# Attention with routed experts: q and k projected head-dimension-major and stacked by DMA through DRAM

**Profile.** How to read it: one execution, slowest core, us unless ns; L and a number is a source line. 1 busy time by engine, 2 the same in 40 slices (tenths; PEclk the granted TensorE clock), 3 DMA queues, 4 the chain that set the end, 5 groups by cost and what they waited for, 6 DMA issues and landing times.

```text
span 912.6 us, 20511 instructions
## 1 busy us (share of the span) xinstructions
PE 796.4 (87%) x5830; PEld 613.4 (67%) x5831; DVE 540.6 (59%) x1575; ACT 435.2 (48%) x800; POOL 389.7 (43%) x421
## 2 busy tenths in 40 slices
PE   3799998988989999999863089999999999999995
PEld 2567666666666766666532078888888888888884
DVE  5677887988999988989779422223232223232231
ACT  2476765767766767767582032222232322232321
POOL 3222243444443444444236424454454444454552
PEclk9899999999999999999975589999999999999998
DMA  4014245011111011111106013233233223233332
GB/s 167 22 61 135 76 129 151 26 48 48 58 58 58 24 58 36 57 58 35 37 24 207 7 33 56 47 53 52 46 49 54 47 47 57 46 50 54 46 52 30
DMA packets 59355, 54.86 MB, mean 60 GB/s; under 512 B 17232, under 2 KB 52816, under 8 KB 59312
## 3 DMA queue, kind: packets, MB, share of 16 engines
q1 hardware_dynamic: 43344, 35.62, 12.8%
q0 software_dynamic: 15680, 18.69, 12.6%
q10 hardware_dynamic: 288, 0.00, 0.0%
HBM read 35.73 MB, written 18.29 MB: 59 GB/s over the span
## 4 chain that ended last, share of the span: by engine, by line
PE 56%; DVE 17%; issue 14%; POOL 5%; DMA 4%; ACT 3%; DVEq 1%; POOLq 0%; SPq 0%; ACTq 0%
PE bank L1389 22%; PE bank L1399 13%; DVE maxes L974 4%; PE bank L1207 4%; PE bank L1185 3%; PE bank L1408 3%; PE bank L1192 3%; PE bank L1222 2%; PE bank L1251 2%; POOL expert_rows L563 2%; DMA work<-max_t 2%; PE bank L1375 2%; DVE work L1046 2%; POOL work L529 1%; ACT work L647 1%
## 5 line engine op out<-in xcount | busy, mean ns | idle before, releaser
L587 POOL DMA_INDIRECT out_rows<-y_sb,row_info x71 | 112.4, 1583 | 182.5 <-DVE y_sb L1143 177.2
L690 ACT ACTIVATE work<-bank 128x512 f32<-128x512 f32 x256 | 149.8, 594 | 78.9 <-PE bank L1251 74.8
L974 DVE TENSOR_REDUCE maxes<-bank 128x2 f32<-128x512 f32 x256 | 171.7, 682 | 23.7 <-PE bank L1222 21.0
L1136 DVE TENSOR_TENSOR hid<-silu,bank 128x512 f32<-128x512 f32 x71 | 48.8, 688 | 202.6 <-PE bank L1389 202.6
L1399 PE MATMUL bank<-w_dn,hid_t 128*128 x568 | 134.4, 380 | 0.8 <-ACT hid_t L757 0.8
L1389 PE MATMUL bank<-hi,rows_hi 128*128 x284 | 118.8, 418 | 6.1 <-issue 5.1
L1222 PE MATMUL bank<-work 96*128 96x256 bf16 x512 | 100.2, 278 | 17.7 <-DVE maxes L974 15.9
L1389 PE MATMUL bank<-hi,rows_lo 128*128 x284 | 112.7, 397 | 0.0
L1251 PE MATMUL bank<-work 98*128 98x256 bf16 x512 | 102.3, 283 | 11.2 <-DMA work<-max_t 7.3
L1389 PE MATMUL bank<-w_lo,rows_hi 128*128 x284 | 111.3, 392 | 0.0
L1399 PEld LDWEIGHTS bank<-w_dn,hid_t 128*128 128x128 f32 x568 | 102.5, 190 | 11.9 <-issue 1.0
(11 more groups left out here) (143 smaller groups left out, 1231.2 us busy)
## 6 DMA issues: line engine op xcount, KB each, us to landing
work<-in_x SPq DMA_DIRECT2D x32, 256.0 KB, 2.9
work<-in_ctx_t SPq DMA_DIRECT2D x16, 256.0 KB, 3.0
w_gu<-in_w_gate SPq DMA_DIRECT2D x4, 1024.0 KB, 6.5
w_gu<-in_w_up SPq DMA_DIRECT2D x4, 1024.0 KB, 9.8
out_rows<-work SPq DMA_DIRECT2D x16, 256.0 KB, 2.2
normed_rows<-work SPq DMA_DIRECT2D x16, 256.0 KB, 2.2
w_dn<-in_w_down SPq DMA_DIRECT2D x4, 1024.0 KB, 9.5
row_info<-expert_rows SPq DMA_DIRECT2D x71, 1.0 KB, 1.7
```

The lines of the kernel that those rows point to most:

```text
L587: nc.gpsimd.indirect_dma_start(out=out[:, :], out_offset=bass.IndirectOffsetOnAxis(ap=row_info[w][:, 0:1].bitcast(U32), axis=0), in_=y_sb[ ...
L690: nc.scalar.activation(probs[h % NPROB], st_bank[h % 2][:, :], ACT.Exp, scale=float(HD) ** -0.5).then_inc(exp_done, 1)
L974: nc.vector.tensor_reduce(maxes[:, v // 8, (v // 4) % 2, 2 * (v % 4):2 * (v % 4) + 2], s_bank[v % 2][:, :].rearrange("p (h s) -> p h s", h ...
```

**Timings so far.**

- median of 3 runs: 921.15 us (920.84 to 926.28)
- profiled execution, span: 912.6 us
- TensorE busy: 796.4 us (87%)
- VectorE busy: 540.6 us (59%)
- ScalarE busy: 435.2 us (48%)
- GpSimd busy: 389.7 us (43%)
- DMA moved: 54.86 MB, mean 60 GB/s

**Task.**

```python
def xattn(q, k, v, Wq, bq, Wk, bk, Wv, bv):            # per sequence: 256 x 256
    qp = einsum('bsd,ed->bse', q, Wq) + bq             # kp, vp alike
    # split in 16 heads of 16 features
    score = einsum('bhqd,bhkd->bhqk', qp, kp) / sqrt(16)
    out = einsum('bhqk,bhkd->bhqd', softmax(score), vp)
    return out.transpose(0, 2, 1, 3).reshape(B, S, 256)
x = x + tanh(g_xattn) * xattn(layernorm(x), ctx, ctx, ...)
x = x + tanh(g_ffn) * ffn(layernorm(x), ...)           # router, top 2 of 8 experts, silu(gate) * up, down
```

**Change tried.** The projection is turned round: the weights are reordered on ScalarE at the start, so that q and k come out with head dimension on the partitions (partition = feature * 8 + head pair, free = 2 heads x 256 tokens). The parts are cut there. The sync engine writes them to a DRAM tensor in the six slots (1.57 MB per element for q and k together, in pieces of 1 KB) and reads them back as stacked rows in two halves of heads. The transposes, their copies and the replication on VectorE are gone. The layer norm of an element moves one step earlier (e+3), and the pipeline starts one step earlier; loads and slots are reordered.

```diff
+        stacked = [[nc.dram_tensor(f"stacked_{'qk'[t]}{k}", [KROWS, H * S], BF16, kind="Internal").ap()
+                    for t in range(2)] for k in range(2)]
...
-            for c in range(-2, FIRST):
+            for c in range(-3, FIRST):
...
+            def spread_out(el):
+                k = el.turn()
+                if el.second():
+                    sp.wait_ge(qk_in[0][k], el.to(-2).landed(32))
+                    sp.wait_ge(qk_in[1][k], el.to(-2).landed(32))
+                sp.wait_ge(part2, el.count(2, 2))
+                sp.wait_ge(part3, el.count(2, 2))
+                for t in range(2):
+                    rows = stacked[k][t].rearrange("(r d) (h s) -> (d h) r s", r=SLOTS, h=H // CHUNK)
+                    for r0, n, of in (((0, 3, 0), (3, 2, 1), (5, 1, 2)), ((0, 3, None), (3, 2, None), (5, 1, None)))[t]:
+                        source = (parts[:, t, 0:n, :] if of is None else
+                                  parts[:, t, of:of + 1, :].to_broadcast([P, n, CHUNK * S]))
+                        sp.dma_start(rows[:, r0:r0 + n, :], source).then_inc(split_out[k], 16)
+            def stacked_in(el, half):
+                k = el.turn()
+                if half == 0:
+                    sp.wait_ge(split_out[k], el.landed(16 * SLOTS))
+                if el.after_first(H, HALF * (half + 1) - 2 * H):
+                    sp.wait_ge(st_ps, el.count(H, HALF * (half + 1) - 2 * H))
+                heads = slice(HALF * half, HALF * (half + 1))
+                for t, to in enumerate((q_st, k_st)):
+                    sp.dma_start(to[k][0:KROWS, heads, :],
+                                 stacked[k][t].rearrange("r (h s) -> r h s", h=H)[:, heads, :]
+                                 ).then_inc(qk_in[half][k], 16)
             def one(step):
+                if nxt.live():
+                    stacked_in(nxt, 1)
...
                     max_rows(step, 1)
+                if prep.live():
+                    spread_out(prep)
+                if lead.live() and lead.c >= 2:
+                    load_ctx(lead)
                 if post.live():
...
                     sp.dma_start(token_tiles(out, post), x1[k]).then_inc(x1_out[k], 16)
+                if prep.live():
+                    stacked_in(prep, 0)
+                if post.live():
                     sp.wait_ge(xn_ready, post.count(QT, QT))
                     sp.dma_start(token_tiles(normed, post), xn[k]).then_inc(xn_out[k], 16)
                 if nxt.live():
                     max_rows(nxt, 0)
+                if isinstance(step.i, int) and step.c in (0, 1, 2, 3, B - 4, B - 3):
+                    for n in {0: (0,), 1: (1,), 2: (2,), 3: (3,), B - 4: (4, 5), B - 3: (6, 7)}[step.c]:
...
+                    residue(0)
+                    residue(1)
+                    third(0)
+                    third(1)
...
+                    nc.scalar.copy(parts[:, j, 0, :], qkf[j]).then_inc(part1, 1)
...
+                    nc.scalar.copy(parts[:, j, 1, :], rest[j]).then_inc(part2, 1)
-            def stack_out(n):
...
...
-            def replicate(el, j):
-            def stack_out(n):
...
...
-                def stack(n, t):
+                def project_heads(t, of, to):
+                    for c in range(CHUNK):
+                        for dt in range(DT):
+                            i = nc.tensor.matmul(to[:, c * S:(c + 1) * S], w_qk[t][:, dt, c, :], of[:, dt, :],
+                                                 start=dt == 0, stop=dt == DT - 1)
+                    i.then_inc(proj_ps, 1)
...
```

More of the change, by code:

```diff
@@ L43 @@
 QT = S // P
-PARTS = 6
-KROWS = PARTS * HD
+SLOTS = 6
+SPLIT = 3
+KROWS = SLOTS * HD
+CHUNK = 2
 MROWS = 2
@@ L194, in program @@
         xhat_t = take(DT * S).rearrange("p (t s) -> p t s", t=DT)
[L195 to L199, removed]
+        qkf = [take(CHUNK * S) for _ in range(2)]
+        rest = [take(CHUNK * S) for _ in range(2)]
+        parts = take(SPLIT * CHUNK * S).bitcast(BF16).rearrange("p (t r s) -> p t r s", t=2, r=SPLIT)
+        w_qk = [take(DT * D).rearrange("p (t c e) -> p t c e", t=DT, c=CHUNK) for _ in range(2)]
+        wv_sb = take(DT * D).rearrange("p (t d) -> p t d", t=DT)
         assert at[0] == PART
[L202 to L205, removed]
+        w_raw = [take(DT * D).rearrange("p (t d) -> p t d", t=DT) for _ in range(2)]
+        bqk = take(2 * CHUNK).rearrange("p (t c) -> p t c", t=2)
         bv_sb = take(D)
@@ L354, in _, with load_x @@
         def _(sp):
[L355 to L359, removed]
+            def load_x(el):
+                k = el.turn()
+                if el.second():
+                    sp.wait_ge(xhat_ready, el.count(QT, -QT))
                     sp.sem_inc(sp_went_on, 1)
-                sp.dma_start(xin[k], token_tiles(x_rows, step)).then_inc(x_in[k], 16)
-                if step.second():
-                    sp.wait_ge(v_ps, step.count(QT, -QT))
+                sp.dma_start(xin[k], token_tiles(x_rows, el)).then_inc(x_in[k], 16)
@@ L364, in load, with load_ctx @@
+            def load_ctx(el):
+                k = el.turn()
+                if el.second():
+                    sp.wait_ge(v_ps, el.count(QT, -QT))
                     sp.sem_inc(sp_went_on, 1)
-                sp.dma_start(ctx_sb[k], ctx_t[:, step.rows()].rearrange("(t p) s -> p t s", p=P)
+                sp.dma_start(ctx_sb[k], ctx_t[:, el.rows()].rearrange("(t p) s -> p t s", p=P)
                              ).then_inc(ctx_in[k], 16)
-            sp.dma_start(xin[0], token_tiles(x_rows, Step(0, 0))).then_inc(x_in[0], 16)
@@ L369, in _ @@
[L369 to L373, removed]
+            load_x(Step(0, 0))
@@ new lines, in _ @@
+            sp.dma_start(w_raw[0], wq_t.rearrange("(t p) n -> p t n", p=P)).then_inc(qk_w_in, 16)
+            sp.dma_start(w_raw[1], wk_t.rearrange("(t p) n -> p t n", p=P)).then_inc(qk_w_in, 16)
+            load_ctx(Step(0, 0))
+            for t, b in enumerate((bq, bk)):
+                for c in range(CHUNK):
+                    sp.dma_start(bqk[:, t, c:c + 1],
+                                 b.rearrange("(h c d w) -> c d h w", c=CHUNK, d=HD, w=1)[c],
+                                 allow_slow_non_contiguous=True).then_inc(bias_in, 16)
@@ L374, in _ @@
             sp.dma_start(wv_sb, wv_t.rearrange("(t p) n -> p t n", p=P)).then_inc(v_w_in, 16)
             sp.dma_start(bv_sb, bv.partition_broadcast(P)).then_inc(bias_in, 16)
+            load_x(Step(0, 1))
+            load_ctx(Step(0, 1))
             sp.dma_start(wr_sb[:, :, :], w_router.rearrange("(t p) e -> p t e", p=P)).then_inc(r_w_in, 16)
-            load(Step(0, 1))
             sp.wait_ge(const_ready, 1)
@@ L395, in max_rows @@
                                  max_t[half][m * HALF:(m + 1) * HALF, :]).then_inc(max_in[k], 16)
-            def one(step):
-                prep, nxt, post = step.to(2), step.to(1), step.to(-1)
-                if prep.live() and step.c >= 0:
-                    load(prep)
+            def spread_out(el):
+                k = el.turn()
+                if el.second():
+                    sp.wait_ge(qk_in[0][k], el.to(-2).landed(32))
+                    sp.wait_ge(qk_in[1][k], el.to(-2).landed(32))
+                    sp.sem_inc(sp_went_on, 1)
+                sp.wait_ge(part2, el.count(2, 2))
+                sp.wait_ge(part3, el.count(2, 2))
+                sp.sem_inc(sp_went_on, 1)
+                for t in range(2):
[5 more added lines that the diff above has]
+            def stacked_in(el, half):
+                k = el.turn()
+                if half == 0:
+                    sp.wait_ge(split_out[k], el.landed(16 * SLOTS))
+                    sp.sem_inc(sp_went_on, 1)
+                if el.after_first(H, HALF * (half + 1) - 2 * H):
+                    sp.wait_ge(st_ps, el.count(H, HALF * (half + 1) - 2 * H))
+                    sp.sem_inc(sp_went_on, 1)
+                heads = slice(HALF * half, HALF * (half + 1))
[3 more added lines that the diff above has]
+                                 ).then_inc(qk_in[half][k], 16)
+            def one(step):
+                ahead, lead, prep, nxt, post = step.to(4), step.to(3), step.to(2), step.to(1), step.to(-1)
+                if nxt.live():
+                    stacked_in(nxt, 1)
+                if ahead.live() and ahead.c >= 2:
+                    load_x(ahead)
                 if step.live():
@@ L619, in _ @@
             nc.scalar.activation(tanh_g[:, :], gates[:, :], ACT.Tanh).then_inc(gate_ready, 1)
+            act.wait_ge(qk_w_in, 32)
+            for t in range(2):
+                for dt in range(DT):
+                    for c in range(CHUNK):
+                        nc.scalar.copy(
+                            w_qk[t][:, dt, c, :].rearrange("p (d h) -> p d h", d=HD),
+                            w_raw[t][:, dt, :].rearrange("p (h c d) -> p c d h", c=CHUNK, d=HD)[:, c, :, :]
+                        ).then_inc(qk_w_ready, 1)
@@ L621, in one @@
             def one(step):
```

(124 more changed lines are left out.)

213 lines of the change are left out of this document (44 added, 169 removed).

**Estimate beforehand.** A DMA loop through the sync engine's queue, no longer full engines, was to bound the attention half: 921 + 16 (loop) + 10 (pipeline filling) = 947 us, expert half untouched; 80% range 893 to 985 us.

**Outcome.** New time over old: 1.0487, so slower.

The kernel after takes 974.4 us against 921.0 us: slower by a factor of 1.0487, 95% interval 1.0423 to 1.0552. The profiled execution of after spans 959.2 us, 46.6 us more than the one of before (912.6 us).

A forecast was written before the change was run, and what follows sets the result against it.

The forecast's parts named there:

- a DMA loop in the steps: Attention steps: write, read-back, maxima behind them and next first score make 29 us, about 1 us more per element, 16 us.
- a longer prologue: Filling of the pipeline: one more stage, a write and read through DRAM before the first score, about 10 us more.
- The engines are no longer the bound: Attention half: VectorE and TensorE, nearly full before, stop setting the time; as the bound they would give about 23 us per element.
- the parts were ready: In the loop: from first score through key projection, ScalarE copies and GpSimd subtractions, 12.4 us until the write.
- the read-back could be issued: In the loop: the read-back waits until the 1.57 MB written have landed in DRAM, about 10 us.
- 27.8 from the count of maxima: Attention half before the change: 166 maxima in 288 us, 16 to an element, make 27.8 us per element.
- The mis-sized term: Pipeline filling before the first score: a write and a read through DRAM, about 10 us more.
- The strongest way to the other side: DMA faster than the loads and early projection close the loop in 24 us, about 875 us; faster by over 1%: 0.25.

**Why the prediction was right on the side and wrong in its main mechanism.**

The kernel was forecast to become slower, 947 us, by a DMA loop in the steps and a longer prologue; it took 974.4 us. The time stayed in the range, but the two terms, 16 us for the loop and 10 us for the prologue, are about half of the loss: the profiled execution became 46.6 us longer, 32.3 us in the sixteen attention steps (first to last transposed score) and 15.5 us in the prologue ahead of them.

**The engines are no longer the bound: right.** VectorE's busy time in the sixteen steps fell from 374.78 to 344.91 us, ScalarE's from 301.20 to 236.38 us, while the steps got longer.

**A loop through the sync engine's queue makes 29 us per element: the number was right by luck, the reason wrong.** The forecast let each step wait for the write of the parts to DRAM, then for the read-back and the maxima issued behind it. The steps did take 29.15 us. But with the maxima issued ahead of the read-back, which cuts that loop, the kernel stayed at 1.0493 times the time of before (1.0487 for the change as it is), and with an eighth of the bytes it took 1.0566. The terms had erred both ways: the parts were ready after 15.3 us, not 12.4; the read-back could be issued 6.4 us after the first write, not 10. The step of before was off as well, 27.13 us where the forecast read 27.8 from the count of maxima, so that the loss per element was 2.0 us and not about 1. The step of the prediction that failed is the premise behind it: only a full engine or a DMA loop was looked for, and the round trips between engines in a fixed order were not.

**The main cause.** TensorE runs its list in order, and the new slots make it ask for results of ScalarE and VectorE before they are there. Its idle time in the sixteen steps rose from 41.4 to 97.3 us, while its busy time fell by only 23.5 us; the difference is the 32.3 us that the steps lost. Moving three operations in TensorE's order, and nothing else, brought the kernel from 1.0487 to 1.0274 times the time of before: the largest gain of the single edits made to the new kernel, though less than half of the whole loss. Waits that a DMA ends are the smaller part: those for the maxima rose from 7.3 to 24.4 us.

**The clock took a share that was not in the sum at all.** TensorE's mean granted clock in the steps fell from 0.95 to 0.88, between its two levels of 1.2 and 2.4 GHz (0.5 and 1.0), and eight matmuls of one shape took 1.99 or 3.37 us in the same step. Four kernels with the same matmuls in the steps (the change as it is, with the maxima first, with fewer bytes, with the three moves) kept TensorE busy there for 369.19, 379.87, 395.36 and 358.67 us at clocks of 0.88, 0.86, 0.83 and 0.90. The clock says how long each was at the lower level: 112, 132, 162 and 88 us. Taking off half of that, as what the lower level cost, leaves 313 to 315 us of busy time in all four. By this estimate the lower level cost 56 us in the steps of after and 22 us in those of before, and the work taken from TensorE was worth 58 us. The idle time, 56 us more, used that up, and the 34 us more at the clock's expense are about what the steps lost.

The clock fell with the waits. Closing or filling them brought it up: over whole executions it was 0.881 and 0.897 for the change as it is, 0.904 to 0.909 with the three moves, and 0.927 to 0.929 with 64 unused transposes per step put into the waits, where the kernel took 1.0389 times the time of before, no longer than without them. The Trainium skill, page "TensorE: Matmul & The Clock Gate", section "HAM oscillation — how this bites in real kernels", says that idle stretches between bursts let the clock fall back; the trace agrees in kind, 0.95 with 41.4 us of idle time in the steps and 0.88 with 97.3 us. The total of the idle time alone does not set the clock: with an eighth of the bytes it was 0.83 with 80.1 us.

**The prologue: right in kind, 15.5 us instead of 10.** The first score came at 61.44 us instead of 45.98. The mis-sized term left out that the maxima wait for the next element's round trip there too: issued ahead of the read-back, they brought the first score to 55.98 us. The rest, 10.0 us, is the size that was forecast for the additional stage; no run took it apart.

**The strongest way to the other side, 875 us by a quicker DMA and an earlier projection: half of it happened.** The DMA was quicker than assumed, yet little came of it, since the steps did not hang on it. What there was to win shows in the kernel before with seven eighths of the stacking left out: 0.9754 times its time, a third to a half of what the work on TensorE suggests.

What stays open: which pattern of waits brings the clock down; and the last part of the loss. With the three moves, the maxima issued ahead of the read-back and 48 unused transposes per step together, the kernel still took 1.0211 times the time of before: in the profiled executions 10.5 us more in the prologue and 8.2 us more in the steps, which had 18.7 us of waits for the read-back. No run put back the order of the loads or the step of the layer norm.

**What to carry to other kernels.**

Work that an in-order engine does while another engine's result is on its way costs less than its duration; before taking it out, look at what the engine will wait for in its place, and move the consumer when the filler goes. When no engine is full after a change and the steps are longer, list the waits of the engine that does the most by releaser: here five groups, 88 of 97 us of idle time, named the places to mend. When matmuls are taken out and the busy time hardly falls, look at the granted clock. A step time that agrees with a forecast does not confirm the mechanism; cutting the supposed loop does.

**What the runs showed of the hardware.**

Some small VectorE operations stretched to the length of a GpSimd operation running beside them. VectorE in one step of the kernel after (361.17 to 390.51 us):

```profile
374.20 1.14 DVE L890 TENSOR_TENSOR key<-eq,prefer 128x16 f32<-128x16 f32 x1
375.37 0.17 DVE L892 TENSOR_REDUCE r<-key 128x2 f32<-128x16 f32 x1
```

and GpSimd at that time:

```profile
374.15 2.27 POOL L555 TENSOR_TENSOR work<-work 128x512 bf16<-128x512 f32 x2
```

The first operation, 16 elements wide, ends with the first of the two subtractions (2.27 us for both); the same operation took 0.17 us earlier in that step, at 367.83 us, with no such subtraction beside it. Not every operation is stretched: the reduction behind it, with one input, took its 0.17 us beside the second subtraction. The stretched one delays the maxima that TensorE's scores of slot 8 wait for (1.64 us). The Trainium skill, page "SBUF — State Buffer", section "SBUF: two separate sides", says that VectorE and GpSimd share a port pair that one of them locks for a whole instruction, the other one blocked, and that a VectorE operation with two inputs in SBUF needs it against a GpSimd operation that reads SBUF; the trace agrees, 1.14 us with two inputs and 0.17 us with one.

Adding work to TensorE did not make the kernel slower: with 704 unused matmuls more in its waits, the granted clock of the steps was 0.94 instead of 0.88, and the kernel took 1.0389 instead of 1.0487 times the time of before, 1% less at the edge of the noise.

The same 2828 matmuls kept TensorE busy for 358.67 us at a mean granted clock of 0.90 and for 395.36 us at 0.83.

A write of 1.57 MB in pieces of 1 KB, six issues, was over within 6.4 us of the start of the first issue, and 3.7 us of that are the issues themselves (1.57 and 2.15 us).
